# First graph layer kept resident with its norm overlapped, second layer's edge loads first, and two row buffers in the first attention

**Profile.** How to read it: one execution, slowest core, us unless ns; L and a number is a source line. 1 busy time by engine, 2 the same in 40 slices (tenths; PEclk the granted TensorE clock), 3 DMA queues, 4 the chain that set the end, 5 groups by cost and what they waited for, 6 DMA issues and landing times. The chain is left out here.

```text
span 2043.7 us, 56560 instructions
## 1 busy us (share of the span) xinstructions
PE 1648.0 (81%) x23017; PEld 1487.3 (73%) x23017; DVE 1464.2 (72%) x2341; ACT 1235.6 (60%) x1973; POOL 891.8 (44%) x559
## 2 busy tenths in 40 slices
PE   5599999964388884468898888884599799999996
PEld 1599999964277663357787777874599788898895
DVE  6788999843577775459999999995588544444545
ACT  1366666621155552278899888994466566666665
POOL 0699999901454544068888889810000000000000
PEclk9799999986599997668999999996799899999998
DMA  1100000002111111311101111002000000000001
GB/s 58 40 15 13 15 12 16 12 9 75 50 39 45 45 52 29 87 41 43 43 11 38 43 42 39 23 23 43 29 26 13 24 29 4 4 1 4 16 1 52
DMA packets 74635, 61.56 MB, mean 30 GB/s; under 512 B 21567, under 2 KB 67282, under 8 KB 74274
## 3 DMA queue, kind: packets, MB, share of 16 engines
q1 hardware_dynamic: 71047, 55.30, 9.4%
q0 software_dynamic: 3328, 2.56, 0.7%
HBM read 43.94 MB, written 13.90 MB: 28 GB/s over the span
## 5 line engine op out<-in xcount | busy, mean ns | idle before, releaser
L2387 ACT ACTIVATE branch_mask<-branch_row,att_att 128x3126 bf16<-128x3126 f32 (+1 forms) x208 | 460.9, 2289 | 44.4 <-DMA branch_row<-dst_row 36.6
L2659 PE MATMUL sage_acc<-sage_cr,sage_hl 128*128 128x448 f32 x1750 | 379.0, 372 | 10.2 <-DVE sage_hl L2775 10.2
L497 POOL DMA_INDIRECT swp_slab<-records,e_rows x100 | 313.6, 3136 | 90.1 <-POOLq L120 56.2
L2659 PEld LDWEIGHTS sage_acc<-sage_cr,sage_hl 128*128 128x128 f32 x1750 | 324.0, 189 | 36.3 <-DVE sage_hl L2775 10.4
L2464 PE MATMUL branch_acc<-branch_v,branch_mask 128*128 128x102 bf16 (+1 forms) x5000 | 298.8, 214 | 60.4 <-DVE branch_mask L2414 38.0
L2685 ACT ACTIVATE sage_cr<-k_C 128x896 fp32r<-128x896 bf16 x250 | 235.3, 945 | 147.4 <-PE sage_acc L2659 142.4
L2420 DVE TENSOR_TENSOR branch_mask<-branch_mask,k_C 128x3126 bf16<-128x3126 bf16 (+1 forms) x208 | 313.4, 1554 | 14.9 <-ACT branch_mask L2387 14.3
L2464 PEld LDWEIGHTS branch_acc<-branch_v,branch_mask 128*128 128x128 bf16 (+1 forms) x5000 | 256.4, 100 | 85.8 <-DVE branch_mask L2414 42.1
L2745 DVE CAST sage_cr<-k_C 128x896 fp32r<-128x896 bf16 x250 | 128.6, 515 | 207.7 <-PE sage_acc L2659 207.7
L2612 POOL TENSOR_TENSOR sage_xr<-sage_xr,sage_b 128x640 f32<-128x640 f32 x5 | 7.9, 1581 | 470.9 <-DMA sage_xr<-x 470.9
L419 PE MATMUL swp_pw<-swp_hot,swp_low_hot 128*128 128x100 bf16 x1568 | 198.7, 216 | 12.3 <-DVE swp_hot L413 8.9
(11 more groups left out here) (312 smaller groups left out, 2905.4 us busy)
## 6 DMA issues: line engine op xcount, KB each, us to landing
branch_row<-dst_row SPq DMA_DIRECT2D x24, 384.0 KB
mean_feat<-in_edge_attr SPq DMA_DIRECT2D x50, 144.0 KB, 2.2
branch_row<-dst_row SPq DMA_DIRECT2D x8, 411.0 KB, 6.2
table<-lin_tab SPq DMA_DIRECT2D x5, 340.0 KB, 4.8
branch_tab<-table SPq DMA_DIRECT2D x8, 212.5 KB
att_sums<-branch_mask SPq DMA_DIRECT2D x8, 212.5 KB, 2.2
mid_sums<-att_sums SPq DMA_DIRECT2D x5, 340.0 KB, 5.2
swp_slab<-records,e_rows POOLq DMA_INDIRECT x100
```

Of the source, the lines that this page charges most:

```text
L497: pool.indirect_dma_start(slab[:, t % 2, j * ROW:(j + 1) * ROW, :].rearrange("p e f -> p (e f)"), None, k.records, bass.IndirectOffsetOnAx ...
L2387: nc.scalar.activation(mask[:, slot(e, s), cols(lo, hi)], row[:, cols(lo, hi)], ACT.Relu, bias=g.att[:, 1, bass.ds(h + s * heads, 1)], sca ...
L2659: ins = pe.matmul(acc[:, bank, 0:hi - lo], hl[:, part, g % RING, :], cr[:, n % CR_SLOTS, lo - first:hi - first], start=g == 0 and part == ...
```

**Starting point.**

| what | us |
|---|---|
| median of 3 runs (2036.4 to 2045.27) | 2038.08 |
| the profiled execution | 2045.48 |
| its span | 2043.7 |
| `sweep_counts` | 60 to 442 |
| `gin_nodes`, first transfer to the next stage's first | 476.86 to 543.62 |
| `mean_layer` from | 543.62 |
| `branch_sums` | 880 to 1399 |
| DVE, ACT and PE busy in 880 to 1399 | 489.96, 463.65, 428.98 |
| DVE, PE and POOL busy in 476.8 to 543.6 | 36.16, 20.75, 23.00 |

**Computes.**

```python
x = _layernorm(x + _L0_gnn_ref(x, src, dst, edge_weight, ...))   # weighted neighbour sum, two linear layers
x = _layernorm(x + _L1_gnn_ref(x, edge_index, ...))              # mean over neighbours, two linear layers
x = _layernorm(x + _L2_gnn_ref(x, src, dst, ...))                # two attention layers, 8 heads and 1 head
x = _layernorm(x + _L3_gnn_ref(x, edge_attr_16, src, dst, ...))  # five rounds of edge-aware mean and linear
```

```python
x = (1.0 + eps) * h + neigh
x = jax.nn.relu(x @ W1 + b1)
x = x @ W2 + b2
return jax.nn.relu(x)
```

**Modification.**

`gin_nodes` is written anew. `x` and `vT` have room for all strips and SP loads them all at the start, each strip with a semaphore of its own; the four constants have one each. `hT` and `y` are put into `vT`'s own columns, `out` into `x`'s. `pH` and `pO` have two buffers. The norm uses DVE's batch-norm instructions; DVE runs the next strip's residual before it scales this one. The two casts of the split move from POOL to ACT.

```diff
+                for i in range(STRIPS):
+                    if i:
+                        sp.dma_start(nodes(i), k.vT[:, i * SW:(i + 1) * SW]).then_inc(v_in[i], 16)
+                    sp.dma_start(x[:, tiles(i), :], strip_of(a["x"], i)).then_inc(x_in[i], 16)
             def _(pool):
                 for i in range(STRIPS):
-                    pool.wait_ge(normed, i + 1)
-                    split_strip(pool, split, out, rest, parts, i)
+                    pool.wait_ge(high, i + 1)
+                    if i:
+                        pool.wait_ge(low, i)
+                    pool.tensor_tensor(rest[:, :, :], x[:, tiles(i), :], parts[:, 0, tiles(i), :],
+                                       ALU.subtract).then_inc(lower, 1)
+                    pool.wait_ge(middle, i + 1)
+                    pool.tensor_tensor(parts[:, 2, tiles(i), :], rest[:, :, :], parts[:, 1, tiles(i), :],
+                                       ALU.subtract).then_inc(low, 1)
...
+                def residual(i):
+                    y = nodes(i).rearrange("p (t f) -> p t f", f=D)
                     dve.wait_ge(o_ready, i + 1)
+                    dve.tensor_tensor(y, pO[:, i % 2, 0:SW].rearrange("p (t f) -> p t f", f=D),
+                                      mid(b2[:, :], STRIP), ALU.add).then_inc(taken, 1)
+                    dve.wait_ge(taken, i + 1)
+                    dve.wait_ge(x_in[i], 16)
+                    link(dve.scalar_tensor_tensor(out=x[:, tiles(i), :], in0=y, scalar=0.0,
+                                                  in1=x[:, tiles(i), :], op0=ALU.max, op1=ALU.add))
+                    for c in range(STRIP):
+                        ins = dve.bn_stats(stats[:, c, :], x[:, i * STRIP + c, :])
+                    ins.then_inc(counted, 1)
+                    dve.wait_ge(counted, i + 1)
+                    for c in range(STRIP):
+                        ins = dve.bn_aggr(mv[:, i % 2, c, :], stats[:, c, :])
+                    link(ins)
+                    dve.tensor_scalar(st[:, i % 2, 0, :], mv[:, i % 2, :, 1], LN_EPS, None, ALU.add).then_inc(var, 1)
+                def norm(i):
+                    dve.wait_ge(std, i + 1)
+                    link(dve.reciprocal(st[:, i % 2, 1, :], st[:, i % 2, 1, :]))
+                    for c in range(STRIP):
+                        t = i * STRIP + c
+                        ins = dve.tensor_scalar(x[:, t, :], x[:, t, :], mv[:, i % 2, c, 0:1], st[:, i % 2, 1, c:c + 1],
+                                                ALU.subtract, ALU.mult)
+                    ins.then_inc(normed, 1)
...
                 hidden(0)
+                hidden(1)
+                spread(0)
                 for i in range(STRIPS):
+                    if i + 2 < STRIPS:
+                        hidden(i + 2)
                     if i + 1 < STRIPS:
+                        spread(i + 1)
+                    act.wait_ge(normed, i + 1)
+                    nc.scalar.activation(parts[:, 0, tiles(i), :], x[:, tiles(i), :], ACT.Copy).then_inc(high, 1)
+                    act.wait_ge(lower, i + 1)
+                    nc.scalar.activation(parts[:, 1, tiles(i), :], rest[:, :, :], ACT.Copy).then_inc(middle, 1)
```

```diff
+                load_group(0)
+                load_group(1)
                 for j in (0, 1):
                     sp.dma_start(w[:, j, :], a[f"w{j + 1}_1"]).then_inc(consts, 16)
...
                 for n, (i, t) in enumerate(steps):
                     add(n)
+                    if n == 0:
+                        pe.wait_ge(consts, 16 * 4)
+                        for j in (0, 1):
+                            ins = pe.transpose(flatB[:, j * D:(j + 1) * D], w[:, j, :], k.ident[:, :])
+                        ins.then_inc(w_turned, 1)
```

```diff
-        row = m.sb("row", [P, LIVE], F32)
+        row = m.sb("row", [P, 2, LIVE], F32)
...
-                    def next_head(e, h):
+                    def next_tab(h):
                         sp.wait_ge(v_ready, h * len(V_PARTS))
                         sp.nop(nofuse=True)
                         load_tab(h)
-                        sp.wait_ge(masked, h * MASKED + (masked_upto[last_direct + 1] - MASKED))
-                        for x in range(len(CHUNKS)):
-                            sp.wait_ge(raised, h * RAISED + (raised_upto[LAST] + x + 1 - RAISED))
-                            sp.nop(nofuse=True)
-                            load_row(h, x)
-                        store(1 - e, h - 1)
...
                     load_tab(0)
+                    load_rows(0, 0)
+                    load_rows(1, 1)
+                    next_tab(1)
+                    store(0, 0)
                     with sp.Fori(1, heads // 2) as u:
                         for e in (0, 1):
-                            next_head(e, u * 2 + e)
+                            load_rows(e, u * 2 + e)
+                            next_tab(u * 2 + e)
+                            store(1 - e, u * 2 + e - 1)
```

The second row finds its place because the room for POOL's DMA descriptors is set by hand:

```diff
-    nc = bacc.Bacc("TRN2", target_bir_lowering=False, num_devices=1)
+    nc = bacc.Bacc("TRN2", target_bir_lowering=False, num_devices=1, dynamic_dma_scratch_size=2048)
```

More of the change, by code:

```diff
@@ L798, in gin_nodes, with tiles, nodes @@
         m = Memory(nc, ctx, "gin")
[L799 to L810, removed]
+        x, vT = m.sb("x", [P, TILES, D], F32), m.sb("vT", [P, NP], F32)
+        rest = m.sb("rest", [P, STRIP, D], F32)
+        stats, mv = m.sb("stats", [P, STRIP, 6], F32), m.sb("mv", [P, 2, STRIP, 2], F32)
+        st = m.sb("st", [P, 2, 2, STRIP], F32)
+        pH, pO = (m.ps(n, [P, 2, 2 * BANK]) for n in ("pH", "pO"))
+        w1, w2, b2 = (m.sb(n, [P, D], F32) for n in ("w1", "w2", "b2"))
+        b1 = m.sb("b1", [P, 1], F32)
+        w1_in, b1_in, w2_in, b2_in = (m.sem(n) for n in ("w1_in", "b1_in", "w2_in", "b2_in"))
+        x_in, v_in = ([m.sem(f"{n}{s}") for s in range(STRIPS)] for n in ("x_in", "v_in"))
+        h_ready, hT_ready, o_ready, taken = m.sem("h_ready"), m.sem("hT_ready"), m.sem("o_ready"), m.sem("taken")
+        counted, var, std, chain, normed, stored = (
+            m.sem(n) for n in ("counted", "var", "std", "chain", "normed", "stored"))
+        high, lower, middle, low = (m.sem(n) for n in ("high", "lower", "middle", "low"))
+        def tiles(i):
+            return slice(i * STRIP, (i + 1) * STRIP)
+        def nodes(i):
+            return vT[:, i * SW:(i + 1) * SW]
         with nc.Block() as block:
@@ L891, in _, with first @@
[L891 to L897 removed]
+                pe.wait_ge(w1_in, 16)
+                def first(i):
+                    pe.wait_ge(v_in[i], 16)
+                    if i > 1:
+                        pe.wait_ge(hT_ready, i - 1)
+                    for lo, hi in halves(SW):
+                        ins = pe.matmul(pH[:, i % 2, lo:hi], w1[:, :], vT[:, i * SW + lo:i * SW + hi],
+                                        start=True, stop=True)
+                    ins.then_inc(h_ready, 1)
@@ L898, in _ @@
+                for i in range(STRIPS):
+                    first(i)
                     pe.wait_ge(hT_ready, i + 1)
-                    if i:
-                        pe.wait_ge(added, i)
+                    if i == 0:
+                        pe.wait_ge(w2_in, 16)
+                    if i > 1:
+                        pe.wait_ge(taken, i - 1)
                     for c in range(STRIP):
-                        ins = pe.matmul(pO[:, c * P:(c + 1) * P], hT[:, c * P:(c + 1) * P], w2[:, :],
-                                        start=True, stop=True)
+                        ins = pe.matmul(pO[:, i % 2, c * P:(c + 1) * P], vT[:, i * SW + c * P:i * SW + (c + 1) * P],
+                                        w2[:, :], start=True, stop=True)
@@ L1001, in _ @@
                 sp.dma_start(b2[:, :], a["b2_1"].partition_broadcast(P)).then_inc(consts, 16)
-                for g in range(GROUPS):
+                for g in range(2, GROUPS):
                     load_group(g)
@@ L2269, in branch_sums @@
         RAISED, MASKED = raised_upto[TILES], masked_upto[TILES]
-        last_direct = max(s for s in range(TILES) if direct(s))
         UNITS = TILES + 1
```

131 lines of the change are left out of this document (43 added, 88 removed).

**Predicted.** Stages follow one another behind barriers, so each stage's gain reaches the end; DVE is busiest in the first attention. Terms 19.0 + 0.6 + 0 + 0 = 19.6 us less took the median 2038.08 to 2018.5, range 2009 to 2029.

**Outcome.** The kernel now needs 0.9% less time.

The changed kernel took 2023.74 us (median of 4 runs, 2021.57 to 2024.08) beside 2038.26 for the kernel before (4 runs, 2036.4 to 2045.27): ratio 0.991, 95% interval 0.9891 to 0.9929. Run once more among the experiments it took 2022.18 beside 2041.95: 0.9904 (0.9887 to 0.9921), 19.8 us less. The forecast was 2018.5, or 19.6 us less. So the sign and the size of the gain came as forecast; the time itself lies 5 us higher, and the two measurements of one and the same change, 14.5 and 19.8 us, differ by as much. The two profiled executions are 23.9 us apart, 2045.48 and 2021.57; that is more than either, since the first was slower than all four runs of its kernel in this measurement and the second the fastest of its four. For the parts, lengths of stages are the better measure.

What follows compares the result with a forecast made beforehand.

Steps and rivals of the forecast that it cites:

- First layer: First stage changed: last POOL subtraction ends at 523.6 instead of 542.65, 19.0 us less; bounds 15 to 22.6.
- The head: First layer's start: TensorE waits for the first vT strip and w1 alone; 2.6 us sooner, at most some 3.5.
- three strips: First layer, the three strips after the first scaling: 6.4 us each on DVE, 19.2 together.
- the tail: First layer's end: the fourth strip's split takes 4.3 us, the fifth's adds 3.6, ending at 523.6.
- The stretched passes: First layer: three of DVE's relu-and-add passes collide with POOL's subtraction and take 2.01 us instead of 0.82.
- chain rival: First layer: ACT and POOL's chain sets strips, period 7.4; 7.8 us less gain, 2026.3; chance 0.11.
- Second layer: Its start: features come earlier, constants land 3.3 us later behind three edge loads; second sum 0.6 us earlier.
- The bound of 3.2: Second layer's best case: 3.2 us less if the constants are not delayed.
- Rows: First attention, second row buffer: ACT's row wait becomes a store wait; 0 us, bounds 7.6 less and 2 more.
- The rival that the row pays: First attention: every wait of DVE past the first head's start goes, 7.6 us more gain, 2010.9; chance 0.09.
- Room: Sweep, smaller descriptor room of 2048 bytes: no gather waits for an earlier one, 0 us.
- The rival of slower gathers: Sweep: gathers wait for descriptor room, 9.1 us each held; one in nearly every tile gives 2237; chance 0.05.

Runs made afterwards that it cites:

- relu_ahead: The changed kernel with ACT doing the relu of the strip three ahead after its first cast, not its second: 2025.03 us beside 2041.14, ratio 0.9906.
- in_order: The changed kernel with DVE scaling each strip right after its own statistics, before the next residual, ACT's roots likewise: 2021.76 us beside 2041.14, ratio 0.991.
- first_layer: The kernel before with the new first layer (gin_nodes) alone: 2024.62 us beside 2041.7, ratio 0.9921.
- own_sums: The changed kernel, two rows, with a separate buffer for the attention head's sums, so ACT waits for DVE's last addition, not the store: 2023.08 us beside 2041.95, 0.9911.
- room_only: The kernel before with only the descriptor room made smaller, 2048 bytes: 2043.13 us beside 2041.95, ratio 1.0008.
- psum_y: The changed kernel with DVE's product plus bias written back into PSUM, so relu-and-add reads one SBUF input: 2023.65 us beside 2041.14, ratio 0.9909.
- rows_room: The kernel before with the first attention's second row buffer and the 2048-byte descriptor room: 2041.25 us beside 2041.7, ratio 0.9998, two long executions left out.

**Why the prediction was right, point by point.**

- **First layer, 19.0 forecast, 20.4 measured over all profiles (65.8 - 44.7 = 21.1 in the first pair).** By steps, in the profiled execution: DVE starts 486.04 - 476.70 = 9.3 us after the stage instead of the 10.6 that the forecast had. The head was worth 3.9 us, not 2.6, and more than its own upper value of 3.5. To the end of the first scaling 8.5 us for 9.0; three strips 18.6 for 19.2; the tail from the fourth scaling to the end 8.3 for 7.9. The step that was mis-sized is the head, by 1.3 us: the forecast let the first product end when all four constants had landed, 7.1 us after the stage's start, but with `w1` alone to wait for TensorE began it after 3.3, in the row below. The stretched passes came three times, as forecast, 2.04, 1.91 and 2.03. The forecast's chain rival, a period of 7.4, is excluded by the strips of 6.2, and relu_ahead shows them without any wait of DVE.

```profile
479.97 2.50 PE L923 MATMUL gin_pH<-gin_vT,gin_w 128*128 128x512 f32 x4 [7.82 <-DMA gin_w<-in_w]
```

- **What of it the title names.** The forecast gave no share to the overlap. in_order shows that it has none that can be seen. The gain is left to the buffers that DVE no longer shares with POOL (8.7 us of waits), the casts moved from POOL to ACT, the norm with fewer full passes, and the earlier head; how it divides among them, but for the head, was not run.
- **Second layer, 0.6 forecast, 2.2 to 2.4 measured.** The constants were to land 3.3 us later behind the three edge loads. They did not: in before SP took 2.02 us to issue the first bias (544.49, then 546.55), in after 0.43, so the last constant was issued 1.1 us later after the stage's start and not 3.3. The forecast took the 2.0 for a fixed cost. The bound of 3.2, constants not delayed, was the nearer one, and behind the new first layer most of it would have come by itself (first_layer).
- **Rows, 0 forecast, 1.5 to 2 us lost.** The mechanism was as told: the store's wait took the row's place, 38.0 us for a forecast of about 40, and DVE's period of 63.4 us a head stayed but for some 0.3. The size was near the upper bound, 2 us, which the forecast gave for each row's load behind the store. In the head shown ACT's fourth unit starts 997.01 - 994.12 = 2.89 us after the store is issued; in the kernel before it was 1020.51 less the start in this row of SP's timeline, 2.61. Over all seven heads these times add up to 19.1 and 16.7 us: 2.4 more. That it is the load behind the store that delays it was not tried apart.

```profile
1017.90 0.36 SPq L2316 DMA_DIRECT2D att_sums<-branch_mask  x1
```

  own_sums takes that back by taking the store out of ACT's way. The rival that the row pays is excluded: with two rows the heads got no shorter, and with both waits gone DVE is still busy for 97% of the time.
- **Room, 0 forecast, 0 measured** (room_only). The rival of slower gathers is excluded. The forecast's gathers of 0.9 and 10 us were two rows; over all hundred they take 0.9 to 19.6 us, 1.26 in the median, and no run tested what holds the long ones.
- **The sum.** 20.4 + 2.3 - 1.8 (the rows over seven heads) = 20.9 us by stages, 14.5 and 19.8 by two pairs of medians, 19.6 forecast. That the sum is so near is in part luck: the first layer brought 1.4 us more than its term and the second 1.7 more, and the rows lost 1.8 that were put at nothing. That the time came out at 2023.74 and not at 2018.5 fits the spread of the medians: the forecast started from 2038.08, and in later measurements the same kernel had medians of 2041.1 to 2042.0, while the changed one had 2022.18.

The Trainium skill, SBUF — State Buffer, section "Who interferes with whom", says that a DVE instruction with at most one input in SBUF and outside the two-port modes does not contend with GpSimd, and that `tensor_scalar` can enter such a mode. The traces agree with both: in psum_y, beside POOL's subtractions, the pass from PSUM took 0.82 us, the statistics 1.07, the addition on five numbers 1.18 for 0.17.

**What to carry to other kernels.**

Before a wait is taken off an engine, ask what it waits for next and whether the engine behind it ever waits: if an engine that sets the pace is busy for 97% of the time, a second buffer in front of it can win no more than the rest, and the transfers that it moves can cost something. Where two engines shut each other out for an instruction, moving one collision only shows the next; count the free time between them before reordering. A gain of 20 us in 2000 is better read from stage lengths of several profiles than from one pair of medians.

**What the runs showed of the hardware.**

- DVE's instruction on 128 x 5 numbers (0.17 us) was held for 1.0 us by one POOL subtraction; five statistics passes (1.07 us) beside POOL's other subtraction were not held.
- POOL is held as well: in in_order its first subtraction of a strip took 2.00 us instead of 1.39 where it started 0.08 us behind DVE's relu-and-add (496.55 and 496.47), and that pass took its 0.82:

```profile
496.55 2.00 POOL L843 TENSOR_TENSOR gin_rest<-gin_x,x_parts 128x640 f32<-128x640 f32 x1 [1.96 <-ACT x_parts L906]
```

- Issuing one bias load of two took SP 1.62 to 2.02 us where the constants came first behind the old first layer, now the first, now the second; behind the edge loads or the new first layer each took 0.42 to 0.59. Why was not tried.
- A room of 2048 bytes for descriptors instead of the default slowed no gather (median 1264 ns in before and room_only, 1048 in rows_room), and the whole kernel took 1.0008 of its time (0.9995 to 1.0021).
